# Summing the scan's states as accumulating transpositions on TensorE, in place of pair sums on GpSimd and identity products

## What was changed

POOL no longer adds pairs. TensorE takes all four products of a unit, each as four transpositions of 128x128 that accumulate in the PSUM bank, with the product as the stationary operand and the identity as the moving one; y then stands there with tokens on the partitions. The skip term D*u is added with swapped operands, in four parts. Behind the scan 16 more transpositions turn y back into PSUM, where the gating reads it. A row of token numbers becomes 16-bit, and one small VectorE instruction moves ahead of the second gating. What POOL and VectorE wait for is renumbered to the new sums.

```diff
@@ product(q), POOL
-                if q % 2 == 1 and f > 0:
-                    pool.wait_ge(s.sum_ok, 3 * f)
-                elif f > 0:
-                    pool.wait_ge(s.pair_ok, f)
-                    pool.wait_ge(s.sum_ok, 3 * f - 2)
+                if f > 0:
+                    pool.wait_ge(s.sum_ok, 4 * f - 2 + 2 * (q % 2))
                 pool.tensor_tensor(prod[:, a:b, :], hs[:, a:b, :], C_buf[:, a:b, :], ALU.mult).then_inc(s.prod_ok, 1)
-            def add_pair(f):
-
-                pool.wait_ge(s.prod_ok, 2 * f + 2)
-                pool.tensor_tensor(prod[:, 2, :], prod[:, 2, :], prod[:, 0, :], ALU.add).then_inc(s.pair_ok, 1)
@@ keep_y(p), ACT
-                act.wait_ge(s.sum_ok, 12 * (p + 1) + (1 if p == 3 else 0))
+                act.wait_ge(s.sum_ok, DS * (p + 1))
@@ PE
-            def sum_state(f, a, ready, count, first=False):
-
-                pe.wait_ge(ready, count)
-                pe.matmul(bank[3][:, :], ident[:, :], prod[:, a, :], start=first, stop=False, skip_group_check=True).then_inc(s.sum_ok, 1)
+            def sum_state(a, first=False):
+
+                for t in range(4):
+                    ins = pe.matmul(bank[3][:, t * P:t * P + P], prod[:, a, t * P:t * P + P], ident[:, :], start=first and t == 0, stop=False,
+                                    is_transpose=True, skip_group_check=True)
+                ins.then_inc(s.sum_ok, 1)
 
             def sum_early(f):
 
                 if f % 4 == 0 and f > 0:
                     pe.wait_ge(s.y_sb, f // 4)
-                sum_state(f, 1, s.prod_ok, 2 * f + 1, first=f % 4 == 0)
+                pe.wait_ge(s.prod_ok, 2 * f + 1)
+                sum_state(0, first=f % 4 == 0)
+                sum_state(1)
 
             def sum_late(f):
 
                 if f < UNITS - 1:
-                    sum_state(f, 3, s.prod_ok, 2 * f + 2)
-                    sum_state(f, 2, s.pair_ok, f + 1)
+                    pe.wait_ge(s.prod_ok, 2 * f + 2)
                 else:
-                    sum_state(f, 0, s.prod_ok, 2 * f + 1)
-                    sum_state(f, 2, s.last_ok, 1)
-                    sum_state(f, 3, s.last_ok, 1)
+                    pe.wait_ge(s.last_ok, 1)
+                sum_state(2)
+                sum_state(3)
                 if f % 4 == 1:
                     p = f // 4
                     pe.wait_ge(s.skip_ok, 2)
-                    t = slice((p // 2) * 512, (p // 2) * 512 + 512)
-                    pe.matmul(bank[3][:, :], skip_diag[:, p % 2, :], u[:, p % 2, t], start=False, stop=False, skip_group_check=True)
+                    for t in range(4):
+                        a = (p // 2) * 512 + t * P
+                        pe.matmul(bank[3][:, t * P:t * P + P], u[:, p % 2, a:a + P], skip_diag[:, p % 2, :], start=False, stop=False, skip_group_check=True)
@@ PE, behind the scan
+            def turn_y(c):
+
+                pe.wait_ge(s.y_sb, 4)
+                pe.wait_ge(s.xn4T_sb, 4 * c)
+                for h in halves:
+                    for t in range(4):
+                        ins = pe.transpose(y_of(c, h)[:, t * P:t * P + P], y_buf[:, h, c * 512 + t * P:c * 512 + t * P + P], ident[:, :])
+                    ins.then_inc(s.y_turned, 1)
+
             turn_x2(0)
+            turn_y(0)
             logits_of_x2(0)
             turn_x2(1)
             own_part(0)
+            turn_y(1)
             logits_of_y(0)
@@ gated(c, h), DVE
-                dve.wait_ge(s.y_sb, 2 * c + 2)
+                dve.wait_ge(s.y_turned, 2 * c + h + 1)
                 dve.wait_ge(s.z_sb, 4 * c + 2 * h + 2)
                 c2 = slice(c * 512, c * 512 + 512)
-                dve.scalar_tensor_tensor(out=u[:, h, c2], in0=y_buf[:, h, c2], scalar=tg[:, 1:2], in1=xnT[:, h, c2], op0=ALU.mult, op1=ALU.mult).then_inc(s.y2_sb, 1)
+                dve.scalar_tensor_tensor(out=u[:, h, c2], in0=y_of(c, h), scalar=tg[:, 1:2], in1=xnT[:, h, c2], op0=ALU.mult, op1=ALU.mult).then_inc(s.y2_sb, 1)
 
             gated(0, 0)
+            mean_over_deviation(3, 1)
             gated(0, 1)
-            mean_over_deviation(3, 1)
             gated(1, 0)
             gated(1, 1)
```

More of the change, by code:

```diff
@@ L121, in __init__ @@
         self.scan_ok = sem("scan_ok")
-        self.pair_ok = sem("pair_ok")
+        self.y_turned = sem("y_turned")
         self.last_ok = sem("last_ok")
@@ L346, in build @@
         idx2 = sb("idx2", [P, NX, 2], I32)
-        token = part(xin[:, 0, 0, 0:1], (1, TOK))
+        token = part(xin[:, 0, 0, 0:1], (1, TOK // 2)).bitcast(F16)
         places = part(wguT[:, 0, 0:1], (1, 3 * TOK)).rearrange("p (b j m) -> p b j m", b=3, m=P)
@@ L370, in of_result, with y_of @@
             return bank[3][:, 0:D]
+        def y_of(c, h):
+            return bank[((0, 3), (6, 7))[c][h]][:, :]
         def x3_of(j):
@@ L628, in _ @@
                     pool_hidden(0)
-                add_pair(f)
             add_square(UNITS - 2)
@@ L1599, in _ @@
             dve.wait_ge(s.scan_ok, STEPS)
-            dve.wait_ge(s.sum_ok, 3 * (UNITS - 1))
+            dve.wait_ge(s.sum_ok, 4 * (UNITS - 1))
             dve.tensor_tensor(prod[:, 2:4, :], hs[:, 2:4, :], C_buf[:, 2:4, :], ALU.mult).then_inc(s.last_ok, 1)
```

## What the kernel has to compute

```python
def step(state, xs):
    d_t, B_t, C_t, u_t = xs
    dA = jnp.exp(d_t[..., None] * A)
    state = state * dA + (d_t * u_t)[..., None] * B_t[:, None, :]
    y_t = jnp.einsum('ben,bn->be', state, C_t)      # sum over the 16 states n
    return (state, y_t)
...
y = y + D[None, :, None] * u
y = y * jax.nn.silu(z)
...
x = x + jnp.tanh(g_xattn[1]) * (that)               # then routing and the experts
```

## Baseline

| | |
|---|---|
| median of three runs | 419.31 us |
| the profiled execution | 418.04 us, span 416.3 us |
| mean granted TensorE clock | 0.929 of full speed |
| busy: TensorE / VectorE / ScalarE / POOL | 346.2 / 312.0 / 263.1 / 280.6 us |
| scan, by the trace | from about 77 us to 204 us |

### Profiler output for the unedited kernel

How to read it: one execution, slowest core, us unless ns; L and a number is a source line. 1 busy time by engine, 2 the same in 40 slices (tenths; PEclk the granted TensorE clock), 3 DMA queues, 4 the chain that set the end, 5 groups by cost and what they waited for, 6 DMA issues and landing times.

```text
span 416.3 us, 7203 instructions
## 1 busy us (share of the span) xinstructions
PE 346.2 (83%) x2010; PEld 252.7 (61%) x2019; DVE 312.0 (75%) x696; ACT 263.1 (63%) x530; POOL 280.6 (67%) x228
## 2 busy tenths in 40 slices
PE   3945964699789889989985189999999999999990
PEld 2431652255346345545674178889988798998870
DVE  2999899989999999899889946555454535354555
ACT  0899999999978887797274344454445454445410
POOL 4200025699998999999623578878787887877740
PEclk9995895699999999999999579999999999999996
DMA  8930503569999999899101339888988888874567
GB/s 226 374 120 0 158 8 101 189 222 296 276 302 302 286 306 305 283 309 293 68 2 40 107 108 212 222 211 237 217 210 219 206 219 198 218 151 96 88 107 245
DMA packets 63482, 80.52 MB, mean 193 GB/s; under 512 B 7058, under 2 KB 43714, under 8 KB 63458
## 3 DMA queue, kind: packets, MB, share of 16 engines
q1 hardware_dynamic: 53456, 64.43, 49.6%
q0 software_dynamic: 8832, 15.74, 18.7%
q10 hardware_dynamic: 1170, 0.08, 0.3%
HBM read 70.13 MB, written 10.09 MB: 193 GB/s over the span
## 4 chain that ended last, share of the span: by engine, by line
PE 32%; POOL 18%; ACT 14%; DVE 14%; DMA 12%; issue 7%; SPq 2%; DVEq 0%; POOLq 0%; ACTq 0%
PE bank L1303 10%; POOL ssm L590 9%; PE bank L1341 8%; PE bank L1296 5%; DMA ssm<-routed,idx 5%; PE bank L1283 3%; DMA arena<-in_L_ffn_w_gate_up 3%; DVE bank L1540 2%; DVE ssm L1545 2%; POOL ffn L609 2%; POOL sums L676 2%; POOL ssm L595 2%; DMA ssm<-bc_rows 2%; DMA du<-sums 2%; ACT ssm L751 1%
## 5 line engine op out<-in xcount | busy, mean ns | idle before, releaser
L665 POOL DMA_INDIRECT ssm<-routed,idx x64 | 66.0, 1031 | 21.8 <-issue 13.7
L1545 DVE TENSOR_TENSOR_SCAN ssm<-ssm,bank 128x512 f32<-128x512 f32 x64 | 78.1, 1221 | 3.3 <-issue 1.0
L590 POOL TENSOR_TENSOR ssm<-ssm,bc_buf 128x1024 f32<-128x1024 f32 x31 | 73.0, 2356 | 7.3 <-DVE ssm L1545 3.4
L676 POOL DMA_INDIRECT sums<-ssm,idx x40 | 67.1, 1677 | 13.4 <-issue 9.8
L1770 DVE SCALAR_TENSOR_TENSOR ssm<-ssm,bank 128x96 f32<-128x96 f32 x64 | 20.0, 312 | 73.7 <-ACT ssm L964 73.6
L1303 PE MATMUL bank<-ssm,wguT 128*128 128x256 bf16 x576 | 72.4, 272 | 0.0
L1303 PEld LDWEIGHTS bank<-ssm,wguT 128*128 128x128 bf16 x576 | 56.1, 97 | 11.9 <-DVE ssm L1762 0.3
L964 ACT ACTIVATE ssm<-bank 128x96 f32<-128x96 f32 x64 | 16.0, 250 | 73.8 <-PE bank L1341 73.8
L1094 PE MATMUL bank<-ssm,ident 128*128 128x512 f32 x98 | 48.2, 605 | 8.1 <-POOL ssm L590 5.0
L1341 PE MATMUL bank<-arena,ssm 128*128 (+1 forms) x256 | 53.3, 331 | 1.6 <-ACT ssm L947 1.1
L1148 PE MATMUL bank<-xs,wguT 128*128 128x512 bf16 x185 | 45.2, 393 | 5.3 <-POOL xs L574 4.6
(11 more groups left out here) (227 smaller groups left out, 685.3 us busy)
## 6 DMA issues: line engine op xcount, KB each, us to landing
bc_buf<-bc_rows SPq DMA_DIRECT2D x32, 512.0 KB, 4.5
ssm<-bc_rows SPq DMA_DIRECT2D x22, 512.0 KB, 5.4
arena<-in_L_ffn_gate_proj SPq DMA_DIRECT2D x32, 192.0 KB
arena<-in_L_ffn_up_proj SPq DMA_DIRECT2D x32, 192.0 KB
arena<-in_L_ffn_down_proj SPq DMA_DIRECT2D x32, 192.0 KB
B_last<-bc_rows SPq DMA_DIRECT2D x10, 512.0 KB, 5.5
sums<-zero_f SPq DMA_DIRECT2D x1, 2304.0 KB, 14.0
arena<-in_L_ffn_w_gate_up SPq DMA_DIRECT2D x1, 2048.0 KB, 11.5
```

The lines of the kernel that those rows point to most:

```text
L590: pool.tensor_tensor(prod[:, a:b, :], hs[:, a:b, :], C_buf[:, a:b, :], ALU.mult).then_inc(s.prod_ok, 1)
L665: pool.indirect_dma_start(out=xe[:, k, :], out_offset=None, in_=routed, in_offset=bass.IndirectOffsetOnAxis(ap=idx2[:, k, 0:1], axis=0)).t ...
L676: pool.indirect_dma_start(out=sums, out_offset=bass.IndirectOffsetOnAxis(ap=idx2[:, k, 1:2], axis=0), in_=ye[:, k, :], in_offset=None, com ...
L1545: dve.tensor_tensor_scan(hs[:, k % 4, :], dA[:, k % 3, :], x[:, :], 0.0, ALU.mult, ALU.add).then_inc(s.scan_ok, 1)
```

## Expected

The prediction took a nearly saturated VectorE to bound the scan. From 419.3 us it took 2.6 us of returning VectorE idle time and added 0.4 us for turning y back: 417.1 us, range 414.3 to 420.0.

## Measured

The kernel now needs 1.0% less time.

The changed kernel took 414.89 us (median of 12 runs, 412.21 to 418.69) against 419.24 us for the kernel before in the same session: a ratio of 0.9895, 95% interval 0.9872 to 0.9917, or 4.4 us less. The forecast was 417.1 us with a range of 414.3 to 420.0. The time is inside the range but moved twice as far as forecast.

A forecast was written before the change was run, and what follows sets the result against it.

The forecast's parts named there:

- the sum: Whole kernel: 419.3 us before, less 2.6 us of VectorE idle time in the scan, plus 0.4 us behind it, gives 417.1.
- VectorE's idle time in the scan comes back, 2.6 us at most: Scan, 77 to 204 us: VectorE's waits for du's copy (1.1 us), B loads (about 1.0) and scans (about 0.5) can return.
- late rows of B: Scan: VectorE idles about 1.0 us behind loads of B queued after loads of C, which wait for POOL's products; can return.
- ScalarE's copy of du: Scan: VectorE idles 1.1 us behind this copy, late because TensorE had fallen behind; lighter TensorE work can return it.
- POOL only matters where others wait for it: Scan: dropping 19 us of POOL pair sums helps only where VectorE, or loads and TensorE behind POOL, wait for it.
- Turning y back costs 0.4 us: Behind the scan: eight more transpositions end at about 215.0 us, delaying the logits' product begun at 214.58; costs about 0.4 us.
- The rival, a lower clock of TensorE in the scan: Scan: sparser TensorE work lowers its clock, late copies stall VectorE at three phase changes; 421.9 us; slower given 0.10.

## Looking back

### Why the prediction was right in direction and wrong in size

**What failed: the sum had no term for the expert loop.** The forecast took the stage behind the scan for untouched but for the turning of y, and of the row of token numbers, whose change to 16 bits stood in the description of the change (the diff printed there leaves its line out), it said nothing. That row is the main cause of the measured 4.4 us. Put into the kernel before by itself it took 417.29 us (ratio 0.9937, 0.9915 to 0.9960) and 416.45 us on a second occasion (0.9932), 2.1 and 3.1 us less than the kernel before beside it; the whole change with that line put back to 32 bits took 420.08 us (0.9991, 0.9957 to 1.0024), no gain that can be measured. From the first gather to the end of the last scatter, the five traces with the 16-bit row and no added fp32 instruction take 163.1 to 163.6 us; the two with the 32-bit row, and the one with the 16-bit row and an fp32 copy behind each comparison, take 165.7 to 166.7: means of 163.4 and 166.1, 2.8 us apart, with no overlap. That 414.89 us still lies in the range of 414.3 to 420.0 us does not bear the sum out, since no term of it stood for the loop.

**How a shorter VectorE instruction shortens a loop in which VectorE is idle half the time (busy 86.9 of 165.7 us before).** In 24 of the 64 experts VectorE compares the row of 1,024 token numbers with the expert's tokens; with the 16-bit row one comparison takes 522 ns instead of 778. In the loop TensorE needs 2.405 us an expert, 19.2 us for eight. POOL issues eight gathers and five scatters in that time: in the rounds from 281 to 302 us it needed 20.83 us before and 20.16 us after. So POOL sets the pace once the lead of eight gathers is used up, and TensorE then stands still until a gather lands: four such stops of 0.5 to 1.1 us beyond its 2.405 us in the trace before, one of 1.2 us after. Behind each of the four stands a scatter of 1.83 to 2.11 us with a comparison on top of it. The other traces agree: with a 32-bit row, or with an fp32 copy behind each comparison, TensorE waited for gathers three or four times from 262 to 402 us, 2.3 to 2.9 us in all; in the five others once, 0.5 to 1.6 us. POOL's transfers get longer where one of these fp32 instructions, with one source, runs beside them: a scatter took 2.11 us instead of 1.61 with a comparison of 0.75 us on top of it. The Trainium skill's page "SBUF — State Buffer", section "SBUF: two separate sides", says that VectorE in a two-port mode locks GpSimd out of a port pair that both share, so that it cannot write the descriptors of its transfers. This case's runs agree in kind, though the longest stretch seen, 0.5 us, is shorter than the comparison of 0.75 us beside it: 24 fp32 copies of 424 ns behind the comparisons brought the time back to 419.65 us (ratio 1.0010, 0.9980 to 1.0040), while 24 statistics instructions of 415 ns in the same place left it at 417.44 us (0.9944, 0.9915 to 0.9973). VectorE is equally busy in both; what differs is the kind of instruction and what it moves (512 numbers read and 512 written, against 256 read and 6 written). So the time of VectorE alone is not the cause. Which port is held was not observed, and no run separates a held port from the amount moved.

**"VectorE's idle time in the scan comes back, 2.6 us at most": about right when it comes, but not in every execution, and not shown by timing.** Three traces with the transpositions have scans of 130.7, 127.8 and 128.2 us, five with pair sums 130.4 to 132.3 us: means of 128.9 and 131.7 us, 2.8 us apart, but overlapping. In the two short ones the waits for late rows of B and for ScalarE's copy of du are gone but for 0.3 us, as argued; in the 130.7 us one a load of B still came late (1.4 us idle) and the copy too (0.6 us). Timed alone the sums gave 0.1% (the interval goes from 0.4% faster to 0.2% slower), and beside the row alone on one chip the whole change was 1.3 us shorter, 415.19 against 416.45 us, with overlapping intervals. So the 1.3 to 2.3 us that the row leaves of the 4.4 are not traced to a cause by timing. How often the scan gets its gain, and why the sums alone took 416 to 418 us in five runs and 420 to 422 us in seven, stays open.

**"POOL only matters where others wait for it" fits the scan.** 19 us of pair sums went from POOL, POOL's idle time before the products rose from 7.3 to 26.9 us, and VectorE's own instructions took the same 1,220 and 680 ns. The same sentence, applied to the expert loop, would have led to the gain: there the chain of waits had POOL and its transfers on it for about 21% of the time.

**"Turning y back costs 0.4 us": right in mechanism, too large.** The logits began 11.19 us behind the last scan instead of 10.72, which is 0.47 us later; at the first gather 0.14 us of it was left (32.33 us behind the scan against 32.19). All three traces with the turn have 32.33 or 32.34 us.

**The rival, a lower clock of TensorE in the scan, did not decide it.** From 140 to 160 us the granted clock was 0.91 in one trace of the whole change and 1.00 in the other; it was 0.91 there in a trace with pair sums, too (1.00 is 2.4 GHz; 0.91 is a mean over a stretch at both of its levels). A lower clock did not make the scan long: with the transpositions and the 32-bit row it was 0.91 there and also from 100 to 120 us, and that scan took 128.2 us, less than the 130.4 us of the kernel before at 1.00 in both.

### What to carry to other kernels

A diff's smallest line can carry its gain: cost each changed instruction in the stage where it runs, by what it shares with its neighbours, even where its engine is idle. In a loop of indirect transfers issued by POOL, count POOL's time for one round against TensorE's; where POOL is longer, look in the timeline for VectorE instructions on top of stretched transfers, and shorten them or use a kind that does not stretch them. Before a stage's idle time is counted as gain, see whether it comes from loads that land differently from one execution to the next.

### What the runs showed of the hardware that was not expected

- An fp32 VectorE instruction with one source, SBUF to SBUF, goes with longer POOL transfers beside it: next to comparisons of 0.78 us the scatters took 1.85 us in the mean and 2.11 at most, 1.61 with none beside them; with copies of 0.42 us the mean of all scatters was 1.67 us. With statistics instructions of 0.42 us it was 1.63 us, and with the 16-bit row and nothing added 1.62 and 1.64.
- The comparison of 1,024 numbers fell only from 778 to 522 ns when its input went from 32 to 16 bits.
- Sixteen accumulating fp32 transpositions of 128x128 took 2.17 us on TensorE, where four identity products of 512 columns took 3.70 us.
